# A four-stage transformer kernel on one core: one merged block at the start of the second stage, its end and the third stage's end sent in another order, and the experts' weights split by other engines

### What is the reference?

```python
xn = _layernorm(x)
x = x + L0_attn(xn) + L0_ffn(xn)
xn = _layernorm(x)
x = x + L1_attn(xn) + L1_ffn(xn)

# L0_attn, after the latents c_q, c_kv and the rotary embedding of q, k
scores = jnp.einsum('bhqd,bhkd->bhqk', q, k) * scale
out = jnp.einsum('bhqk,bhkd->bhqd', softmax(scores), v)
out = out.transpose(0, 2, 1, 3).reshape(b, s, H * DH) @ w_out.T + residual

# L1_ffn
gate = softmax(xt @ Wg + bg)                # [4096, 8], the best 2 are chosen
for e in range(8):
    h = relu(xt @ W1[e] + b1[e])            # 256 -> 1024
    y = h @ W2[e] + b2[e]                   # 1024 -> 256
    out = out + sel[:, e:e + 1] * y
```

### What does the change do?

Stage a loses its first block: the loads of the weights get a semaphore each, the latents go third in SyncE's queue, and the splitting is done at the head of the engines' own programs. At the end of stage a, the last sequence's output product goes in two halves of four head pairs, into four banks; the last group's inverses are spread by a product with a 0/1 matrix (`one_row`) in place of the trip through memory; and the copy of the spare rows is issued earlier. At the end of stage b, `invert(7)` goes ahead of `store(6)`, and the padding rows are sent from ScalarE's queue after its last casts. In stage c, for e from 1 to 5, ScalarE and VectorE split the weights of e + 2 in eighths, four a tile; GpSimd does experts 1 and 2 and one last eighth (four if the expert has a single tile); weights are loaded one expert earlier; the wait for the second bias moves behind the tile's subtractions; and GpSimd waits for a tile's sending at the head of the next, the first time being let through.

```diff
@@ -687,8 +689,17 @@
...
-        with ExitStack() as ctx2:
-            raw = {n: ctx2.enter_context(nc.sbuf_tensor(f"a_raw_{n}", [P, f], F32)) for n, (_, f) in names.items()}
-            with nc.Block() as block:
-                @block.sync
-                def _(sp):
-                    for n, (src, _) in names.items():
-                        sp.dma_start(raw[n][:], src).then_inc(loaded, 16)
-                    for dst, src in ((ident, ident_d), (neg_blocks, neg_blocks_d), (cos, rope_c), (sin, rope_s), (wo, wo_t)):
-                        sp.dma_start(dst[:], src).then_inc(loaded, 16)
-
-                @block.scalar
-                def _(act):
-                    act.wait_ge(loaded, 16 * (len(names) + 5))
-                    for n in names:
-                        nc.scalar.copy(w_hi[n][:], raw[n][:]).then_inc(w_split, 1)
...
-                    for i, n in enumerate(names):
-                        dve.wait_ge(w_split, i + 1)
-                        nc.vector.tensor_tensor(w_lo[n][:], raw[n][:], w_hi[n][:],
-                                                ALU.subtract).then_inc(w_lo_done, 1)
-                    dve.wait_ge(w_lo_done, len(names))
...
+        raw = {n: sb(f"raw_{n}", [P, f]) for n, (_, f) in names.items()}
...
-        for t in range(NT):
-            number("out", B - 1, t)
...
+        spread_bank = [pT[:, 0, :], pT[:, 1, :], pA[:], pD[:]]
+        last_bank = [pG[t // 2][:, t % 2, 0:D] for t in range(NT)]
...
                     sp.dma_start(x_t[:], tokens(part, b)).then_inc(part_in, 16)
...
                 def store(b):
-                    wait_read(sp, "out", b, NT - 1)
+                    if b == B - 1:
+                        sp.wait_ge(last_added, NT)
+                    else:
+                        wait_read(sp, "out", b, NT - 1)
                     sp.dma_start(tokens(x1, b), x_t[:]).then_inc(stored, 16)
...
+                def raw_for(n):
+                    sp.dma_start(raw[n][:], names[n][0]).then_inc(raw_in[n], 16)
+
+                raw_for("q")
+                raw_for("k")
                 latents_for(0)
+                for dst, src in ((sin, rope_s), (cos, rope_c)):
+                    sp.dma_start(dst[:], src).then_inc(tables_in, 16)
+                raw_for("v")
+                for dst, src in ((ident, ident_d), (neg_blocks, neg_blocks_d)):
+                    sp.dma_start(dst[:], src).then_inc(masks_in, 16)
                 swap(0)
                 swap(1)
                 part_for(0)
+                sp.dma_start(wo[:], wo_t).then_inc(wo_in, 16)
+                sp.dma_start(one_row[:], one_row_d).then_inc(one_row_in, 16)
                 for u in range(UNITS):
                     b, p = divmod(u, NP)
                     if u + 2 < UNITS:
@@ -878,10 +871,11 @@
                         part_for(b)
                     if p == NP - 3 and b + 1 < B:
                         latents_for(b + 1)
-                spread(UNITS // GROUP - 1)
+                    if u == 2 * NP:
+                        sp.wait_ge(stored, 16)
+                        sp.dma_start(tokens(x1, B), tokens(x1, 0)).then_inc(spare_done, 16)
                 store(B - 1)
                 sp.wait_ge(stored, 16 * B)
-                sp.dma_start(tokens(x1, B), tokens(x1, 0)).then_inc(spare_done, 16)
                 sp.wait_ge(spare_done, 16)
...
+                def project_last(half):
+
+                    if not half:
+                        pe.wait_ge(norm_done, NP // 2 * (B - 1) + NP // 4)
+                        for n in (len(rounds) - 2, len(rounds) - 1):
+                            pe.wait_ge(round_read[n % 2], n // 2 + 1)
+                    for p in range(half * NP // 2, (half + 1) * NP // 2):
+                        if half:
+                            pe.wait_ge(last_norm, p - NP // 2 + 1)
+                        for t in range(NT):
+                            last = nc.tensor.matmul(last_bank[t], att[:, (NP * (B - 1) + p) % RA, t * P:(t + 1) * P],
+                                                    wo[:, p * D:(p + 1) * D], start=(p == 0), stop=(p == NP - 1))
+                            if p == NP - 1:
+                                last.then_inc(last_out, 1)
+
+                def spread_last():
+                    pe.wait_ge(one_row_in, 16)
+                    pe.wait_ge(inv_done, 2 * (UNITS // GROUP))
+                    pe.wait_ge(att_out, UNITS)
+                    for g in range(GROUP):
+                        nc.tensor.matmul(spread_bank[g], one_row[:, g, :], inv[:], start=True, stop=True).then_inc(last_spread, 1)
+
+                pe.wait_ge(w_lo_done, 2)
                 for u in (0, 1):
                     queries_and_keys(u)
+                pe.wait_ge(w_lo_done, 3)
                 for i in range(2):
                     values(0, 0, i)
                 for t in range(NT):
                     scores(0, t)
+                pe.wait_ge(masks_in, 32)
                 transpose_maxima(0)
+                pe.wait_ge(fills, 3 + GROUP)
                 for u in range(UNITS):
                     for t in range(NT):
                         if t == NT - 1 and u + 1 < UNITS:
@@ -1008,8 +1030,9 @@
                         transpose_maxima(u + 1)
                 weigh(UNITS - 1, NT - 1)
                 collect_sums(UNITS - 1)
-                for t in range(NT):
-                    project_out(B - 1, t)
+                project_last(0)
+                spread_last()
+                project_last(1)
...
+
+                for s in spent:
+                    dve.sem_clear(s)
+                for i, n in enumerate(names):
+                    dve.wait_ge(w_split, i + 1)
+                    nc.vector.tensor_tensor(w_lo[n][:], raw[n][:], w_hi[n][:], ALU.subtract).then_inc(w_lo_done, 1)
+                dve.wait_ge(tables_in, 32)
...
                 for half in range(2):
                     invert(UNITS // GROUP - 1, half)
-                for k in (UNITS // 2 - 2, UNITS // 2 - 1):
-                    normalise(k)
+                dve.wait_ge(att_out, UNITS)
+                dve.wait_ge(part_in, 16 * B)
+                for g in range(GROUP):
+                    u = UNITS - GROUP + g
+                    dve.wait_ge(last_spread, g + 1)
+                    nc.vector.tensor_tensor(att[:, u % RA, :], att[:, u % RA, :], spread_bank[g], ALU.mult).then_inc(last_norm, 1)
                 for t in range(NT):
-                    add_out(B - 1, t)
+                    dve.wait_ge(last_out, t + 1)
+                    nc.vector.tensor_tensor(x_t[:, t, :], last_bank[t], x_t[:, t, :], ALU.add).then_inc(last_added, 1)
...
-                qk_high(0)
-                qk_high(1)
+                for n in names:
+                    act.wait_ge(raw_in[n], 16)
+                    nc.scalar.copy(w_hi[n][:], raw[n][:]).then_inc(w_split, 1)
                 for i in range(2):
                     values(0, 0, i)
+                    qk_high(i)
...
-                def end_experts():
...
@@ -1389,8 +1425,9 @@
                     if b >= 1:
                         invert(b - 1)
                         if b == B:
-                            end_experts()
-                        store(b - 1)
+                            store(b - 2)
+                        if b != B - 1:
+                            store(b - 1)
...
+                def end_experts():
+
+                    act.wait_ge(counted, 6)
+                    act.dma_start(out[T:T + TILE, :].rearrange("(t p) d -> p t d", p=P), pad[:, :, 0:D]).then_inc(padded, 16)
+                    for e in range(NE):
+                        count = act.value_load(counts[0:1, e:e + 1], min_val=0, max_val=T)
+                        act.dma_start(rows[bass.ds(count + e * CAP, TILE), :].rearrange("(t p) d -> p t d", p=P),
+                                     pad[:]).then_inc(padded, 16)
+
...
+        def wait_split(eng, e):
+            if e in (1, 2):
+                eng.wait_ge(pool_splits, e)
+            elif e > 2:
+                eng.wait_ge(splits, e - 2)
+
+        def wait_raw(eng, e):
+            eng.wait_ge(raw_in[e % RW], 16 * (e // RW + (e % RW > 0)))
+
+        def by_engines(e):
+
+            return e >= 1 and e + 2 < NE
+
+        def piece(e, i, k):
+
+            return e % RW, bass.ds((i % 2) * (WIDE // 2) + k * PIECE, PIECE)
...
-                    if e >= 1 and e + 2 < NE:
-
-                        if e >= 2:
-                            sp.wait_ge(splits, e - 1)
-                        load_weights(sp, e + 2)
+                    if e + 3 < NE:
+
+                        wait_split(sp, e)
+                        load_weights(sp, e + 3)
...
-                    if e:
-                        pe.wait_ge(splits, e)
+                    wait_split(pe, e)
                     with pe.Fori(0, tiles_of(pe, e)):
...
+                def cast(e, i, k):
+                    w, at = piece(e, i, k)
+                    nc.scalar.copy(w_hi[w][:, at], raw[w][:, at]).then_inc(cast_done[k], 1)
...
```

(136 more changed lines are left out.)

13 lines of the change are left out of this document (removed).

### What did one profiled run look like?

One profiled execution on the slowest core, in us unless ns is written; L12 is line 12 of the kernel. 1 busy time (PEld: TensorE's weight loads), 2 busy tenths in 40 slices (PEclk: granted clock), 3 DMA queues, 4 the chain that ended last, 5 costly groups with the idle time before them and its releaser, 6 DMA issues. The chain is left out here.

```text
span 2144.4 us, 35007 instructions
## 1 busy us (share of the span) xinstructions
PE 1887.9 (88%) x12812; PEld 1311.8 (61%) x12812; DVE 1249.5 (58%) x1748; ACT 900.7 (42%) x1537; POOL 1333.1 (62%) x854
## 2 busy tenths in 40 slices
PE   5996599999999999999999947888874999997898
PEld 4886344544545454454545425666653899997898
DVE  5773466567566656656566525777651666565443
ACT  5884244434343433424344304333311455554455
POOL 3643388778687887868788613464552666666533
PEclk9998799999999999999999978999986999999999
DMA  3323213232231323223132222222324333333222
GB/s 134 109 99 134 59 40 79 50 99 50 70 79 30 99 50 99 50 70 80 30 99 50 60 83 74 60 74 63 81 65 149 79 80 84 75 84 76 35 46 41
DMA packets 82465, 159.15 MB, mean 74 GB/s; under 512 B 14705, under 2 KB 64113, under 8 KB 76401
## 3 DMA queue, kind: packets, MB, share of 16 engines
q1 hardware_dynamic: 67312, 133.79, 22.4%
q0 software_dynamic: 14592, 18.40, 5.3%
q10 hardware_dynamic: 432, 5.24, 0.6%
HBM read 81.23 MB, written 44.17 MB: 58 GB/s over the span
## 5 line engine op out<-in xcount | busy, mean ns | idle before, releaser
L1123 ACT ACTIVATE a_pr<-a_pT 128x1024 f32<-128x1024 f32 x256 | 261.9, 1023 | 427.5 <-PE a_pT L946 427.5
L1156 POOL TENSOR_TENSOR a_total<-a_total,a_pr 128x1024 f32<-128x1024 f32 x128 | 320.8, 2506 | 148.0 <-ACT a_pr L1123 147.7
L1028 DVE TENSOR_REDUCE a_row_max<-a_pG 128x2 f32<-128x1024 f32 x256 | 309.1, 1220 | 149.2 <-PE a_pG L920 149.1
L2073 DVE TENSOR_TENSOR c_h_lo<-c_h,c_h_hi 128x256 fp32r<-128x256 f32 x288 | 210.9, 749 | 193.7 <-ACT c_h_hi L2052 176.2
L959 PE MATMUL a_pA<-a_pr,a_v 128*64 128x512 f32 x1024 | 276.6, 618 | 0.1
L2052 ACT ACTIVATE c_h<-c_pU,c_b_c 128x256 f32<-128x256 f32 x288 | 138.5, 481 | 233.4 <-PE c_pU L103 231.8
L1156 POOL TENSOR_TENSOR a_total<-a_pr 128x1024 f32<-128x1024 f32 x64 | 151.7, 2371 | 57.4 <-ACT a_pr L1123 57.2
L1137 POOL TENSOR_TENSOR a_by_cos<-a_by_cos,a_swapped 128x1024 f32<-128x1024 f32 x64 | 155.5, 2430 | 48.9 <-DMA a_swapped<-a_by_sin 48.9
L1022 DVE TENSOR_TENSOR a_by_sin<-a_pG,a_sin 128x1024 f32<-128x1024 f32 x64 | 78.3, 1224 | 143.0 <-PE a_pG L103 138.0
L1144 POOL TENSOR_TENSOR a_qk_lo<-a_by_cos,a_qk_hi 128x1024 fp32r<-128x1024 f32 x64 | 157.6, 2463 | 2.3 <-ACT a_qk_hi L1093 2.3
L2109 POOL DMA_INDIRECT out_x<-c_y,c_ids x72 | 114.8, 1594 | 40.7 <-DVE c_y L2081 21.5
(11 more groups left out here) (254 smaller groups left out, 4887.9 us busy)
## 6 DMA issues: line engine op xcount, KB each, us to landing
a_swapped<-a_by_sin SPq DMA_DIRECT2D x256, 128.0 KB, 2.3
a_inv_by_head<-mid_inverses SPq DMA_DIRECT2D x32, 512.0 KB, 5.9
c_x_t<-mid_rows SPq DMA_DIRECT2D x37, 272.0 KB, 2.8
mid_latents<-f_c_parts SPq DMA_DIRECT2D x8, 1024.0 KB, 3.9
a_latent_parts<-mid_latents SPq DMA_DIRECT2D x8, 1024.0 KB, 7.3
d_raw<-in_weights SPq DMA_DIRECT2D x3, 2048.0 KB, 7.9
c_raw<-in_weights SPq DMA_DIRECT2D x3, 2048.0 KB, 8.3
f_x_t<-in_x SPq DMA_DIRECT2D x8, 512.0 KB, 3.8
```

The lines of the kernel that those rows point to most:

```text
L1028: nc.vector.reduce_max(row_max[:, u % 2, :, t], pair[:], AX.X).then_inc(read, 1)
L1123: nc.scalar.activation(pr[:, n % RP, :, :], pT[:], ACT.Exp, scale=SCALE).then_inc(exp_done, 1)
L1156: nc.gpsimd.tensor_tensor(total[:, u % 2, :, :], before, pr[:, n % RP, :, :], ALU.add).then_inc(summed, 1)
L2073: nc.vector.tensor_tensor(h_lo[:, m % RH, :], h[:, m % RH, :], h_hi[:, m % RH, :], ALU.subtract).then_inc(h_lo_done[m % RH], 1)
```

### What were the times without the change?

| | |
|---|---|
| time, median of 3 runs | 2141.55 us (2141.39 to 2142.24) |
| profiled execution, its own time | 2146.12 us |
| its span | 2144.4 us |
| TensorE busy | 1887.9 us (88%) |
| TensorE weight loads | 1311.8 us (61%) |
| VectorE busy | 1249.5 us (58%) |
| ScalarE busy | 900.7 us (42%) |
| GpSimd busy | 1333.1 us (62%) |
| mean granted TensorE clock | 0.956 of full speed |

### Did it help?

The edit saved 2.8% of the run time.

| | before | changed |
|---|---|---|
| time, median | 2141.89 us (2141.39 to 2142.78) | 2081.72 us (2079.97 to 2087.38) |
| ratio, with its 95% interval | 1 | 0.9723 (0.9704 to 0.9742) |
| profiled execution, its own time | 2146.12 us | 2079.97 us |
| its span | 2144.4 us | 2078.3 us |

A forecast was written before the change was run, and what follows sets the result against it. The prediction took most of the kernel as bound by TensorE (88% busy), with gains where it stands idle: 11 + 16 + 5 + 18 = 50 us, so 2092 us, range 2070 to 2114.

The forecast's parts named there:

- Start of the second stage: Second stage's start: a semaphore per load, latents third and no block barrier start TensorE's first product near 210; 11 us.
- End of the second stage: Second stage's end: half the output product fills the wait, selection-matrix products replace the memory trip, copy leaves the end; 16 us.
- End of the third stage: Third stage's end: sending the last sums ahead of an earlier store, padding rows on another queue; perhaps 5 us.
- The expert stage's start: Expert stage's start: nothing expected; bias wait gone, but first tile queues behind a 2 MB load, buffer freed late.
- The expert stage's middle: Expert stage: weight pieces on ScalarE and VectorE remove most of TensorE's 20.1 and 10.8 us waits, some tiles shorten; 18 us.
- The way to the other side: Expert stage: new casts and subtractions cost 4 us in some 18 tiles, first tile 8; near 2205 us; slower, chance 0.03.

### Why was the prediction right, and which of its terms were off?

The main cause of the gain is idle time of TensorE taken away at three places: the start of the second stage, its end, and the ends of the experts in the fourth. In the profiled executions TensorE stood idle for 256.5 us before and 195.4 after. With the second stage's changes alone the kernel took 2101.15 us, ratio 0.9835 (0.9812 to 0.9857), 35.2 us less; with the expert stage's change alone 2120.39 us, ratio 0.9929 (0.9906 to 0.9952), 15.2 us less. Together that is 50.4 of the 60.2 us; the remaining 9.8 are hardly more than the uncertainty of these differences (about 8, from the three intervals), and no run gives them a cause. The forecast was 2092 us from a sum of 50 us, and 2081.72 came.

The mechanisms of the two large terms were right, but that the sum came so near is in part luck. By the stretches of the two traces the terms measured 16.8 us for 11 (start of the second stage), 17.7 for 16 (its end), -0.9 for 5 (end of the third), -4.7 for nothing (start of the expert stage) and 23.9 for 18 (its middle): 52.8 us, in which some 13 us too little and 11 too much nearly cancel.

- Start of the second stage, forecast 11 us from loads with a semaphore each and the latents third in the queue. Right for what was counted: the first product moved from 223.16 to 210.30, VectorE's first rotation, which the forecast put behind the splitting of v, from 226.12 to 215.00, and with ScalarE's order left as it was the first negated maxima (VectorE's row maxima of the first scores, from which the softmax starts) came 250.0 - 238.8 = 11.2 us earlier. What was left out is that ScalarE now copies the first values before it waits for the second unit's rotated queries: TensorE had stood 5.75 us for the bank that those copies free. That is another 5.6 us (238.8 to 233.2).
- End of the second stage, forecast 16 us from half of the last output product filling the wait, a spreading product in place of the trip through memory, and the copy of the spare rows moved away. From the last inverses to the third stage's first load it went from 38.9 to 21.2 us, 17.7. Of these 14.0 lie before the end of the last product (31.4 to 17.4 us after the inverses begin) and 3.7 behind it, where the copy of the spare rows had been: right in mechanism, and nearly in size.
- End of the third stage, forecast 5 us for sending the last sums ahead of an earlier store and the padding rows from another queue. This step failed. The sums were indeed sent 0.6 us after their last copy began instead of 7.0, but the stretch from that copy to the expert stage's first load became no shorter (34.4 to 35.3 us; 33.8 and 33.3 with only the second or only the expert stage changed, which keep the old order). The earlier trip met GpSimd's split of the first expert's weights: VectorE's small maximum before the reciprocal took 6.48 us instead of 0.20. With that split held back until after the reciprocal the stretch was 30.2 us. So sending first would have been worth 3.1 to 4.2 us, most of the forecast, and this collision took it. The whole kernel's time with the split held back, 2080.40 us, does not resolve that. The prediction did not look at what GpSimd runs at that moment.
- The expert stage's start, forecast as no change: from the stage's first load to the first sending the changed kernel took 38.8 us instead of 34.1. The 2 MB load ahead of the first rows costs 5 us (10.0 instead of 5.1 us to the first cast; 5.8 with the rows' load put first). That VectorE no longer waits for the bias there gave nothing back, because the output tile is freed only after GpSimd's first split (VectorE's first output, at 1634.42, had waited 4.45 us for GpSimd), and that split's weights are also asked for behind the cast. The prediction names the load and the late buffer, and took the bias wait that is gone to make up for them.
- The expert stage's middle, forecast 18 us: from first to last sending 457.4 to 433.5 us, 23.9, of which 22.2 lie at the ends of five experts. The direction and the engine were right: with the wait for a tile's sending put back at the tile's end the middle took 443.3 us, and with one more cast and subtraction of GpSimd behind five experts' last tiles 461.5. So the new place of that wait is worth 9.8 us, which was in the change and not in the sum, and the rest of the stage's change about 14 (457.4 - 443.3): mostly the split's move to the other engines, as the 18.2 us of that extra work show, though the weights' earlier load was not tried by itself. Of the path, splitting delays sending and that VectorE's buffer, one part was misread: the single wait of 10.8 us that the forecast counted with it is TensorE waiting for the split weights themselves (GpSimd's last quarter ended 1.1 us before it did). Steady tiles went from 12.14 to 11.82 us.
- The way to the other side, ScalarE's casts and VectorE's pieces holding up each tile, did not come about: TensorE waited 11.9 us in the last 406 us where it had waited 30.9 in the last 429. There is little room, though: with a cast and a subtraction of GpSimd in each tile as well, as in the kernel before, a steady tile took 13.34 us and the kernel 2118.94.

The traces' difference has some 14 us more in the third stage, from its first load to its last copied sums (334.7 to 320.8 us). Its code is the same there but for the place of one store. The two other traces with the old order took 325.6 and 328.9 us, the six others with the new one 319.8 to 331.6, so most of it is one execution's difference from another, and it isn't counted.

### What carries over to other kernels?

At a seam between stages, list what the first instruction of each engine waits for, and the order in which each engine takes its first jobs; here a first cast that waited for all the loads and one copy in the wrong place cost 11.2 and 5.6 us. Where an engine both sends results and prepares data, what it does after the last result of a loop delays the first of the next: move that work, or put the wait where other work can run first. Before a short step on VectorE is moved earlier, look at what GpSimd runs at that time: here a step of 0.20 us became one of 6.48.

### What was not expected of the hardware?

VectorE's maximum over 128x64 began at 1570.25, during GpSimd's second subtraction, and ended with the fourth, 6.48 us later: GpSimd's subtractions followed one another without a wait, and VectorE got no turn between them. It thus waited for three instructions, not for one.

A small load of one queue was slow at times beside a large one of another. GpSimd's load of the rows' numbers, 256 values, lands 2.3 us after its issue in the median and 7.0 at most. The longest one was issued at an expert's start, at 1782.08 us, just when SyncE asked for 2 MB of weights, and GpSimd waited 6.31 us for it; the longest one before the change (issued at 1829.45) came 1.7 us after such a request too. Others, issued within 2 us of such a request, were in use 3.5 to 3.9 us after their issue, and that the weights are the reason was not tried by itself.

The stretch from the first to the seventh sums of the third stage took between 227.8 and 239.0 us in ten traces, though its code is the same in all. So single times of this kernel differ by several us, and a difference of 5 us has to be read in its own stretch. What moves that stretch stays open.
